# Attention norms applied by ACT, and reordered copies, gates and ranks in the two expert stages of a two-layer transformer kernel

## The diff under test

In the attention stages the last step of each layer norm, which DVE did as (x - mean) * rstd, is done by ACT as rstd * x + shift. POOL makes shift = 0 - mean * rstd with two further small operations after the power that gives rstd. The bf16 casts of the mask, the identity and the counting marks move from the start of the first stage to turn 4 of layer a. In the tile stage ACT copies the turned x of the next tile ahead of the activation of chunk 0, DVE splits it in chunk 0 in place of chunk 1, and the routing weights' arithmetic is spread over slots and begins before the tiles. In the last stage the spread gates have two PSUM banks in place of one, the logits are written into the bank of the turned x and read there by the sigmoid (one DVE copy less), the rank takes three DVE operations in place of five (the table of ties is now -1.2e-38 below the diagonal), ACT copies the finished y ahead of an activation, and the slots are reassigned.

```diff
+            def scale_and_shift(b, var_eps, mean_var, rstd, shift, ready, done):
+
+                pool.wait_ge(ready, b.counted(1, 1))
+                pool.tensor_tensor(rstd[:], var_eps[:], m.neg_half[:], ALU.pow).then_inc(done, 1)
+                pool.wait_ge(done, b.counted(3, 1))
+                pool.tensor_tensor(shift[:], mean_var[:, 0:NT, 0], rstd[:], ALU.mult).then_inc(done, 1)
+                pool.wait_ge(done, b.counted(3, 2))
+                pool.tensor_tensor(shift[:], m.zero[:], shift[:], ALU.subtract).then_inc(done, 1)
...
                     if s == tail.at("add_out") and tail.layer.norm_out:
-                        pool.wait_ge(eps_done, tail.local().counted(1, 1))
-                        pool.tensor_tensor(m.rstd[:], m.var_eps[:], m.neg_half[:], ALU.pow).then_inc(rstd_done, 1)
+                        scale_and_shift(tail.local(), m.var_eps, m.mean_var, m.rstd, m.shift, eps_done, rstd_done)
...
+            def norm_apply(b, src, dst, rstd, shift, s_ready, s_done):
+
+                act.wait_ge(s_ready, b.counted(3, 3))
+                for tile in range(NT):
+                    act.activation(dst[:, tile, :], src[:, tile, :], ACT.Identity, bias=shift[:, tile:tile + 1], scale=rstd[:, tile:tile + 1]).then_inc(s_done, 1)
...
+                        norm_apply(b, m.y_out[:, rt1.r], m.rows[:, b.r], m.rstd_rt, m.shift_rt, rt_rstd, rt_normed)
+                    if s == tail.at("norm_out") and tail.layer.norm_out:
+                        if tail.i is not None or tail.c >= RING:
+                            act.wait_ge(stored[tail.r], tail.back(RING).used(16))
+                        norm_apply(tail.local(), m.y, m.y_out[:, tail.r], m.rstd, m.shift, rstd_done, y_done)
...
+            def causal_constants():
+
+                dve.wait_ge(loaded_first, 16 * 3)
+                dve.tensor_copy(m.ident_bf[:], m.ident[:]).then_inc(const_ready, 1)
+                dve.wait_ge(loaded[0], LOADED[0])
+                dve.tensor_copy(m.mask[:], m.mask_f32[:].unsqueeze(1).to_broadcast([P, WG, P])).then_inc(const_ready, 1)
+                if route:
+                    dve.memset(rt.tally[:, 0, 0, :], 0.0).then_inc(marked, 1)
+                    dve.wait_ge(const_loaded, 32)
+                    dve.tensor_copy(rt.marks[:], rt.marks_f32[:]).then_inc(marked, 1)
+
             dve.wait_ge(loaded_first, 16 * 3)
-            dve.tensor_copy(m.ident_bf[:], m.ident[:]).then_inc(const_ready, 1)
             dve.wait_ge(loaded[0], LOADED[0])
-            dve.tensor_copy(m.mask[:], m.mask_f32[:].unsqueeze(1).to_broadcast([P, WG, P])).then_inc(const_ready, 1)
+            if layers[0].causal:
+                causal_constants()
             dve.wait_ge(rows_cleared[0], 1)
             dve.wait_ge(v_cleared[0], 2)
...
+                if t.i is None and t.c == 4 and not layers[0].causal:
+                    causal_constants()
...
-                    if s == tail.at("norm_out") and tail.layer.norm_out:
-                        if tail.i is not None or tail.c >= RING:
-                            dve.wait_ge(stored[tail.r], tail.back(RING).used(16))
-                        norm(tail.local(), m.y, m.y_out[:, tail.r], m.stats, m.mean_var, m.var_eps, m.rstd,
-                             (stats_done, aggr_done, eps_done, rstd_done, y_done), 1)
...
-SLOTS_2 = {"split": (2, 12, 12, 12), "stats": 0, "norm": 0, "turn_x": 0, "route": 1, "score": 2, "turn_y": 4, "stats_y": 5, "rank": 6, "weigh": 11, "turn_gates": 12, "norm_y": 12}
+SLOTS_2 = {"split": (2, 12, 12, 12), "turn_x": 0, "route": 2, "score": 3, "turn_y": 6, "stats_y": 7, "rank": 6, "weigh": 9, "turn_gates": 12, "norm_y": 10}
...
-        ps_gate = psum("ps_gate", [P, 1 if gated else 2, TOK])
+        ps_gate = psum("ps_gate", [P, 2, TOK])
         ps_y = psum("ps_y", [P, 1 if gated else 2, TOK])
         ps_turn = psum("ps_turn", [P, TOK])
-        ps_logits = psum("ps_logits", [P, BT, E])
-        GR = 1 if gated else 2
+        if not gated:
+            ps_logits = psum("ps_logits", [P, BT, E])
+        else:
+            ps_logits = ps_turn[:, 0:BT * E].rearrange("p (t e) -> p t e", t=BT)
+        GR = 2
...
-                    if positive(count := b.counted(SCALED, g)):
+                    if positive(count := b.counted(SCALED, g - 1)):
...
+                            if new.there():
+                                pe.wait_ge(score_done, new.counted(1, 1))
...
+                        if gated:
+                            pe.wait_ge(lo_ready, new.counted(1, 1))
...
-                    if cur.there():
-                        activate(cur, s)
-                        if not gated and s % per_gate == 1:
-                            copy_gate(cur, s // per_gate)
                     if gated and s == BEHIND and old.there():
                         act.wait_ge(second_done, old.counted(chunks, chunks))
                         if positive(count := old.counted(1, 0)):
                             act.wait_ge(y_turned, count)
                         act.activation(y_t[:], ps_y[:, 0, :], ACT.Copy).then_inc(y_copied, 1)
+                    if cur.there():
+                        activate(cur, s)
+                        if not gated and s % per_gate == 1:
+                            copy_gate(cur, s // per_gate)
...
-                        act.wait_ge(to_score, new.counted(1, 1))
-                        act.activation(shifted[:], logits[:], ACT.Sigmoid).then_inc(score_done, 1)
+                        act.wait_ge(routed, new.counted(1, 1))
+                        if positive(count := new.counted(1, 0)):
+                            act.wait_ge(rows_ready, count)
+                        act.activation(shifted[:], ps_logits, ACT.Sigmoid).then_inc(score_done, 1)
...
-            def rank_of(values, n, outer, out, links, parts=range(5)):
+            def rank_of(values, n, outer, out, links, parts=range(3)):
 
                 shape = [P, outer, n, n]
                 gt = greater.rearrange("p t e f -> p (t e f)")[:, 0:outer * n * n].rearrange("p (t e f) -> p t e f", t=outer, e=n)
-                eq = equal.rearrange("p t e f -> p (t e f)")[:, 0:outer * n * n].rearrange("p (t e f) -> p t e f", t=outer, e=n)
                 others, own = values.unsqueeze(2).to_broadcast(shape), values.unsqueeze(3).to_broadcast(shape)
+                ties = before[:, 0:n, 0:n].unsqueeze(1).to_broadcast(shape)
                 if 0 in parts:
                     dve.wait_ge(chained, links.made())
-                    dve.tensor_tensor(gt, others, own, ALU.is_gt).then_inc(chained, 1)
+                    dve.tensor_tensor(gt, others, own, ALU.subtract).then_inc(chained, 1)
                     links.next()
                 if 1 in parts:
-                    dve.tensor_tensor(eq, others, own, ALU.is_equal).then_inc(chained, 1)
+                    dve.wait_ge(chained, links.made())
+                    dve.tensor_tensor(gt, gt, ties, ALU.is_gt).then_inc(chained, 1)
                     links.next()
                 if 2 in parts:
...
-                dve.tensor_tensor(scaled[:, place(c), :], mixed[:, place(c), :], ps_gate[:, 0, :], ALU.mult).then_inc(scaled_done, 1)
+                dve.tensor_tensor(scaled[:, place(c), :], mixed[:, place(c), :], ps_gate[:, c % GR, :], ALU.mult).then_inc(scaled_done, 1)
...
+            pool.wait_ge(base_set, 1)
+            pool.wait_ge(weighing, 1)
+            pool.tensor_tensor(power[:], base[:], gap[:], ALU.pow).then_inc(powered, 1)
...
-                    if cur.there():
-                        activate(cur, s)
                     if s == 0 and new.there():
                         act.wait_ge(xt_done, new.counted(1, 1))
                         if positive(count := new.counted(1, 0)):
                             act.wait_ge(lo_ready, count)
                         ln = rt.table("ln")
                         act.activation(x_t[:], ps_turn[:], ACT.Identity, bias=ln[:, 1:2], scale=ln[:, 0:1]).then_inc(xt_copied, 1)
+                    if cur.there():
+                        activate(cur, s)
...
-                    if s == 1 and out.there():
-                        dve.wait_ge(y_turned, out.counted(1, 1))
-                        if out.i is not None or out.c >= TRING:
-                            dve.wait_ge(stored[out.r], out.back(TRING).used(16))
-                        dve.tensor_copy(y_rows[:, out.r].rearrange("p t d -> p (t d)"), ps_back[:]).then_inc(rows_done, 1)
-                    if s == 1 and new.there():
+                    if s == 0 and new.there():
                         dve.wait_ge(xt_copied, new.counted(1, 1))
                         if positive(count := new.counted(C, -C)):
                             dve.wait_ge(first_done, count)
                         dve.tensor_copy(x_hi[:, q], x_t[:]).then_inc(x_rounded, 1)
                         dve.wait_ge(x_rounded, new.counted(1, 1))
                         dve.tensor_tensor(x_lo[:, q], x_t[:], x_hi[:, q].bitcast(F32), ALU.subtract).then_inc(lo_ready, 1)
```

(63 more changed lines are left out.)

76 lines of the change are left out of this document (30 added, 46 removed).

## The computation

```
x = layernorm(x + attn_a(x))            # 16 heads of 4, left half of x, no mask
x = layernorm(x + ffn_b(x))             # ffn_b: layernorm, causal attention (16 heads of 8), residual,
                                        #   layernorm, router, top 2 of 8 experts of 512 units (gelu), residual
x = layernorm(x + attn_c(x))            # causal attention, 16 heads of 8
x = layernorm(x + ffn_e(x))             # sigmoid router: 2 of 4 groups, then top 4 of 16 experts of 96 units
                                        #   (silu(g) * u), plus one shared expert
layernorm(x) = (x - mean) / sqrt(var + 1e-5)
rank of expert e = number of experts f with a larger score, or with an equal score and f < e
```

## Baseline

| what | value |
|---|---|
| time, median of 3 runs (range) | 1606.01 us (1605.7 to 1606.31) |
| the profiled execution: time, span | 1602.71 us, 1601.0 us |
| busy over the span: PE, DVE, ACT, POOL | 1344.3, 1199.2, 810.4, 569.8 us |
| layer a, 160 to 410 us: PE, DVE, ACT busy of 250 us | 239.57, 202.21, 163.89 us |
| layer c, 1050 to 1230 us: PE, DVE, ACT, POOL busy of 180 us | 161.33, 148.86, 102.44, 104.24 us |
| tile stage, 750 to 790 us: PE, DVE, ACT busy of 40 us | 36.96, 35.03, 31.67 us |
| last stage, 1300 to 1550 us: PE, DVE, ACT busy of 250 us | 229.85, 195.18, 79.46 us |
| granted TensorE clock, mean | 0.955 |

### Its profile

How to read it: one execution, slowest core, us unless ns; L and a number is a source line. 1 busy time by engine, 2 the same in 40 slices (tenths; PEclk the granted TensorE clock), 3 DMA queues, 4 the chain that set the end, 5 groups by cost and what they waited for, 6 DMA issues and landing times. The chain is left out here.

```text
span 1601.0 us, 30806 instructions
## 1 busy us (share of the span) xinstructions
PE 1344.3 (84%) x9441; PEld 975.3 (61%) x9441; DVE 1199.2 (75%) x2853; ACT 810.4 (51%) x1510; POOL 569.8 (36%) x925
## 2 busy tenths in 40 slices
PE   3999999999999998449996389988898199989897
PEld 2677767667766766337775266666675166655554
DVE  4788888878888788468885388888885377777775
ACT  1566666666555555247775155555555143333331
POOL 5000000135667666633433556666644000000000
PEclk9999999999999999779998599999999599999999
DMA  5233332122222221134443322222111300101000
GB/s 203 87 123 99 96 110 57 41 47 48 59 61 60 58 53 45 42 109 133 151 143 98 92 60 61 63 60 55 48 35 26 122 14 1 28 19 32 15 14 13
DMA packets 113933, 107.29 MB, mean 67 GB/s; under 512 B 21328, under 2 KB 93328, under 8 KB 113552
## 3 DMA queue, kind: packets, MB, share of 16 engines
q1 hardware_dynamic: 105600, 89.89, 20.4%
q0 software_dynamic: 4672, 11.54, 2.4%
q10 hardware_dynamic: 3536, 4.34, 0.8%
HBM read 47.40 MB, written 37.36 MB: 53 GB/s over the span
## 5 line engine op out<-in xcount | busy, mean ns | idle before, releaser
L932 DVE TENSOR_REDUCE ab_neg_max<-ab_ps_max 128x2 f32<-128x512 f32 (+1 forms) x448 | 298.8, 685 | 78.1 <-PE ab_ps_max L667 58.0
L839 ACT ACTIVATE ab_probs<-ab_ps_exp 128x512 f32<-128x512 f32 (+1 forms) x512 | 271.3, 543 | 143.2 <-PE ab_ps_exp L647 72.8
L667 PE MATMUL ab_ps_max<-k_blocks,ab_q_stack 128*128 128x512 f32 x448 | 216.3, 486 | 21.2 <-DMA k_blocks<-ab_k_stack 15.8
L649 PE MATMUL ab_ps_exp<-ab_q_shift,k_blocks 128*128 128x256 f32 x768 | 204.8, 322 | 0.9 <-ACT ab_probs L839 0.8
L839 ACT ACTIVATE c_probs<-c_ps_exp 128x384 f32<-128x384 f32 x256 | 121.6, 490 | 83.5 <-PE c_ps_exp L647 78.4
L1534 ACT ACTIVATE e_hidden<-e_ps_h 128x512 f32<-128x512 f32 (+1 forms) x104 | 62.1, 597 | 196.0 <-PE e_ps_h L1424 195.8
L932 DVE TENSOR_REDUCE c_neg_max<-c_ps_max 128x2 f32<-128x512 f32 (+1 forms) x192 | 127.7, 686 | 38.2 <-PE c_ps_max L669 24.0
L649 PEld LDWEIGHTS ab_ps_exp<-ab_q_shift,k_blocks 128*128 128x128 f32 x768 | 145.4, 193 | 16.4 <-ACT ab_probs L839 3.4
L1401 POOL TENSOR_TENSOR e_rstd<-e_var_eps,e_neg_half 128x4 f32<-128x4 f32 x8 | 8.1, 1010 | 331.6 <-DVE e_var_eps L1611 331.6
L667 PEld LDWEIGHTS ab_ps_max<-k_blocks,ab_q_stack 128*128 128x128 f32 x448 | 86.9, 195 | 62.8 <-DVE ab_neg_max L932 37.1
L1452 PE MATMUL e_ps_y<-e_scaled,e_w_out 128*128 128x512 f32 (+1 forms) x208 | 106.5, 595 | 8.4 <-ACT e_y_t L1560 8.4
(11 more groups left out here) (330 smaller groups left out, 3482.4 us busy)
## 6 DMA issues: line engine op xcount, KB each, us to landing
routing_slots_x<-ab_zeros SPq DMA_DIRECT2D x64, 284.0 KB, 3.2
e_w_raw<-in_r_weights SPq DMA_DIRECT2D x23, 514.5 KB, 4.3
k_blocks<-ab_k_stack SPq DMA_DIRECT2D x64, 128.0 KB, 2.6
k_blocks<-c_k_stack SPq DMA_DIRECT2D x64, 128.0 KB, 2.6
e_x_in<-routing_slots_x SPq DMA_DIRECT2D x23, 256.0 KB, 2.7
routing_slots_y<-e_y_rows SPq DMA_DIRECT2D x23, 256.0 KB, 2.0
k_blocks<-ab_k_stack SPq DMA_DIRECT2D x128, 32.0 KB, 2.0
after_stage<-ab_y_out SPq DMA_DIRECT2D x32, 128.0 KB, 2.2
```

The lines of the kernel that those rows point to most:

```text
L649: ins = pe.matmul(bank[:, kt * S:kt * S + S], keys, m.q_shift[:, b.r, G, :], start=(kt == 0), stop=True, skip_group_check=True)
L667: ins = pe.matmul(bank, queries, blocks, start=True, stop=not causal, skip_group_check=True)
L839: act.activation(m.probs[:, h % (2 * WG), 0:b.layer.EW], ps_exp[:, h % 2, 0:b.layer.EW], ACT.Exp, scale=SCALE).then_inc(exp_done, 1)
L932: dve.tensor_reduce(m.neg_max[:, qt, GH * G + heads.start:GH * G + heads.stop], ps_max[:, n % 2, :].rearrange("p (h k) -> p h k", h=nh), A ...
```

## Timing with the edit

Faster: a run takes 1.6% less time than it did.

The changed kernel takes 1579.6 us (median; 1576.37 to 1580.25) against 1605.86 us for the kernel before on the same chip: 0.9842 of it, with an interval of 0.9825 to 0.9859. The gain is 26.3 us (1605.86 - 1579.6), where 41 were forecast; the forecast time was 1565 us.

What follows compares the result with a forecast made beforehand. The prediction took TensorE (PE) to bound every stage touched, with waits left to remove. Gains of 18 + 2 (last stage), 10 (tile stage), 5 (start) and 6 (attention) made 41 us, hence 1565 us, between 1544 and 1588.

Steps and rivals of the forecast that it cites:

- The last stage: Last stage: second bank and earlier copy of y to gain 18 us, the shorter rank 2 us in the first block.
- The two waits named: Last stage, per 200 us: PE idles 9.2 us because the single gate bank comes free late, 6.0 for the copy of y.
- later they only relieve DVE: Last stage: the rank's two dropped DVE operations, about 1.2 us each, give 2 us in the first block, then only relieve DVE.
- The start: Start: PE waits 6.70 us for a DVE operation behind the casts of mask and marks; moving them gains 5 us.
- The tile stage: Tile stage: PE waits 5.7 us in 80 for x's low part, 13 us over about 180; the earlier copy saves 10.
- The attention stages: Layers b and c: DVE's relief shortens PE's waits, against ACT waiting for POOL; 6 us net gain, nothing in layer a.
- Layer a: First attention layer: no gain from moving the norms, counted at nothing.
- The story of a slower kernel: Attention: ACT's wait for POOL delays exponentials 2 us in each of 32 causal turns; 64 us lost, 35 won, 1635 us; slower 0.07.
- the four gains: Whole kernel: last stage 18 + 2, tile stage 10, start 5, attention stages 6 us.

## Afterwards

### Why the prediction was right in its sign and too high in its size

**The main cause.** The last stage made the kernel faster: with that part alone the kernel took 1581.47 us against 1603.33, a gain of 21.9 us, where the whole change gains 26.3 on its own chip (ratio 0.9842). Within the stage the gain needs its pieces together. The second gate bank, the early copy of y (the finished output) and the shorter rank each take away a different wait of PE in the same block, and a wait that is left can take over what another one saved:

| last stage of the changed kernel with | kernel, kernel before (us) | ratio | last stage (us; kernel before 338.2) |
|---|---|---|---|
| one gate bank, short rank, early copy of y | 1601.69, 1603.33 | 0.9989 | 334.9 |
| two banks, long rank, late copy of y | 1604.26, 1604.88 | 0.9994 | 337.3 |
| two banks, long rank, early copy of y | 1588.19, 1603.69 | 0.9898 | 324.1 |
| all of it | 1579.6, 1605.86 | 0.9842 | 313.9 |

With one bank PE idles 17.9 us in 200 for it, where the kernel before idles 9.2. With two banks but the long rank and the late copy, it idles 8.0 for the scaled product, 6.3 for the copy of y and 5.4 for the rows of gates (the routing weights, which the rank leads to). In both of these kernels two of the last five blocks also hold a stretch at 1.2 GHz, so the waits are not all of what they lost. With all three pieces 8.8 us in 200 for the scaled product are left; in one such block of 36.7 us DVE works from 1402.43 to 1424.9 us without a listed gap.

**The last stage was forecast at 18 us from waits and 2 from the rank; 24.3 were measured** in the two traces. The two waits named, 9.2 for the bank and 6.0 for the copy in 200 us, did go. The step that was mis-sized is that the rank's two dropped operations gain 2 us in the first block and "later they only relieve DVE". With the five-operation rank and its two later slots put back alone, the kernel took 1588.19 us against 1603.69 (0.9898, where the whole change has 0.9842) and the last stage 324.1 us against 313.9, so the short rank is worth 9 to 10 us. PE waits behind the long rank in every block (5.4 us in 200 for the rows of gates), and not only in the first, which was 24.25 us long with it and 21.22 without. The waits for bank and copy, counted at 18, gave about 14 in that kernel (338.2 to 324.1, with the logits read in place and the other moved slots). So two errors, one up and one down, nearly met in the stage's total, and a sum of single waits would have failed for a part of the change: the bank, taken without the rank and the copy, was worth nothing that could be measured.

**The start, forecast at 5 us, gave 5.8.** The wait of 6.70 us behind the casts became 1.91. The first copy of q stands at 19.4 to 20.8 us in the six kernels with the casts moved and at 25.2 in the two without.

**The tile stage was forecast at 10 us; the stretch around it gave 2.4.** The step that failed is that PE's 5.7 us in 80 of waiting for the low part of x is time to be won by an earlier copy. It fell to 2.0, but the tiles stayed 7.2 us apart: the cast of x now stands beside POOL's subtractions. There it takes 1412 ns in place of 418, hidden's low part takes 953 in place of 770, and DVE has hardly any idle time left: busy 39.66 us of 40 (750 to 790 us) where it was 35.03 before. The weight load of the second product then waits 5.7 us in 80 for that low part. With POOL's second subtraction cut to an eighth the tiles stood 6.40 us apart, that wait was gone, and the kernel took 1562.85 us against 1603.33 (0.9751), about 15 us less than with the whole change. So DVE beside POOL paces the changed kernel's tiles, and not PE. The trace of the kernel before held a hint: the cast of hidden's high part, which stood beside POOL there, took 1063 ns where DVE's other three casts of that size took 418 to 421. In the changed kernel it takes 420; the stretching went over to the cast of x. The Trainium skill, page "SBUF — State Buffer", section "Who interferes with whom", says that a VectorE instruction with two SBUF inputs contends with a GpSimd instruction that reads SBUF, that a cast in a two-port mode can too, and that the one that comes second is blocked until the first ends. The trace agrees: in the pair looked at, POOL's subtractions started first, and the two operations of DVE ended 0.55 and 0.29 us after them.

**The attention stages were forecast to gain 6 us net; they lost about 6.** The step that failed is the weighing of two effects, of which the wrong one was thought the larger. The relief of DVE hardly shortened PE's wait for DVE's maximum, 5.9 to 5.4 us in 100 of layer c; DVE was not full there even before (busy 148.86 us of 180). Against it ACT, which runs its list in order, waits 1.1 us in each of layer c's first turns for POOL's three operations, then spends 0.88 on the norm, and the exponentials stand behind both; PE waits 1.1 us for them. In the drain of c, its last turns, when no new one starts, that wait is 2.58 us, and the granted clock falls to 0.60 in the next 10 us and 0.72 in the 10 behind, where the kernel before has 1.00. With the norms back on DVE and all else as changed, the kernel took 1573.06 us against 1603.33 (0.9808, where the whole change has 0.9842), about 5 less. The intervals of the two ratios overlap; the drain of c, 64.9 to 65.3 us in the five kernels with the norms on ACT and 58.4 to 61.5 in the three without, shows the loss more clearly. Layer a, counted at nothing, gained 2. The Trainium skill, page "PSUM — Partial Sum Buffer", section "Engine vs sequencer instructions", calls the queues of ScalarE, VectorE and GpSimdE strict first-in-first-out; the trace agrees with 1.14 us of ACT standing before a norm and the exponential starting only behind it.

**The story of a slower kernel**, in which ACT's wait for POOL delays the exponentials by 2 us in each of 32 causal turns, had the right mechanism and a size too large: 1.1 us in c's first turns, and no such wait of ACT in the later turns, which even went from 20.4 to 19.9 us apart while the first went from 19.7 to 20.9.

The sum by the traces: start -5.8, tile stage -2.4, attention +6, last stage -24.3 gives -26.5, against 26.3 measured. The time fell between the 1544 and 1588 us named although two of the four gains did not come: tile stage and attention fell some 20 us short together, and last stage and start gave some 5 more than forecast. That the range held them is its width more than its reasons.

**Open:** why the first and the later turns of c part ways was not tested; POOL's own wait for DVE's variance ahead of the norm differs, 1.8 us per turn in the first and 0.7 in the later ones. How much of the drain's loss is the clock and how much the wait itself was not separated. Where the 1.0 us per block of the last stage comes from that PE's busy time lost, with the same 136 matmuls, was not found. What paced the tiles of the kernel before was not tested, as POOL's work was cut in the changed kernel alone. The short rank was not parted from the two earlier slots. The early copy of y was not taken back with the short rank kept, and the norms on DVE were not joined to the cut of POOL's work.

### What to carry to other kernels

Where one block holds several waits of the bounding engine, remove them together and test them together; a part of the removal can measure as nothing (ratios 0.9989 and 0.9994 here, against 0.9842 for all), and the list of waits tells which is next. Moving an operation from a busy engine to a less busy one also moves its wait: look at what stands behind it in the new engine's list and how long the inputs take to come. Before an operation of DVE is moved in time, look at what POOL does at the new time, and read the mean duration of the same operation in both places.

### What the runs showed of the hardware that was not expected

- An operation of DVE on SBUF that runs beside a subtraction of POOL is stretched past the end of POOL's: a cast of 128x512 from 0.42 to 1.31 us, a subtraction from 0.69 to 1.59. It counts as busy, so it shows as a higher mean and not as a wait. With POOL's second subtraction of the tile stage cut to an eighth, PE was busy for all of 40.00 us (780 to 820 us), where the changed kernel has 38.45.
- Short waits of TensorE can be followed by a lower clock, which costs time of its own. With the long rank and the late copy of y, waits of 1.33 and 1.25 us were followed by 3.4 us at 1.2 GHz in two of the last five blocks, with matmuls of 0.63 us in place of 0.39. Those blocks took 40.7 us, the others, with the same wait at 1.17 to 1.33 us and the clock at 2.4 GHz, 38.9 to 39.3. In the drain of layer c 2.58 us of idle time were followed by 10 us at a mean granted clock of 0.60, with matmuls of 0.58 us in place of 0.39.
- POOL's operations on 128x2 values take 0.72 us for the power and 0.19 and 0.20 us for the two others, with gaps between them: 1.28 us from the power's start to the last one's end (978.28 to 979.56).
